# Two attention layers on one core: another split of the mask work between TensorE and ACT for each layer, and another order of the small operations

## The chip, the cores and the metric

The kernel runs on one core of one Trainium2 chip. A core has TensorE (matrix multiply), ACT (activation functions), DVE (vector operations), POOL (general vector operations) and SP, which here only issues transfers. Each has a queue of its own that it works through in order, and they are tied together by semaphores. The metric is the time of one execution on the device, in microseconds.

## The reference

`x` is 16 x 512 x 256, in float32. It goes through two layers of masked attention with 8 heads of 32, each behind a layer norm with a ReLU and each added to `x`:

```
h = maximum(layernorm(x), 0)
x = x + L0(h, adj)       # q, k, v = h @ w_qkv; softmax of q.k / sqrt(32) where adj is not 0;
                         # o = (attn @ v) @ w_proj + b_proj; result o + layernorm(o) * gamma + beta
h = maximum(layernorm(x), 0)
x = x + L1(h, adj)       # q, k, v with biases; scores / sqrt(32) + (1 - adj) * -1e9; softmax;
                         # (attn @ v) @ Wo + bo
```

`adj` is 512 x 512 and symmetric, the same for all batches and heads. The two layers need the same attention, but layer 0 has a second layer norm behind its output projection (on TensorE's result `proj`), and layer 1 has biases on q and k.

## The kernel before

**Units and steps.** One batch element in one layer is a unit: 16 units of layer 0 and then 16 of layer 1. The program is software-pipelined over units. Step `t` computes the scores by key, the exponentials and the first half of the attention product of unit `t` (in the code `t.has(0)`), the row maxima of unit `t+1`, the q/k projection of unit `t+2`, the input layer norm of unit `t+3`, the row sums, normalisation and output projection of unit `t-1`, and in layer 0 the second layer norm of unit `t-2`. The middle steps of each layer are loops of two steps a pass; the first and last ones are written out.

**Quarters.** A step has 8 slots, one for each head, and each slot 4 quarters, one for each tile of 128 keys: 32 quarters, written (slot, quarter). In each quarter TensorE makes one tile of scores by key (line 825) into one of three PSUM banks `score_k`, and one tile of scores by query for the next unit (line 835) into one of two banks `score_q`. ACT takes the exponential of the first (line 570); DVE adds the mask to the second and takes the row maximum (line 638). POOL adds up the exponentials of each head (lines 432 and 436). All other work is hung at chosen quarters, by lists of places such as `QK_AT`, `V_AT`, `OUT_AT` and `CENTRE_AT`, and by places written into the functions `step` (TensorE, ACT) and `work_of` (DVE). An engine does the operations of a quarter in the order of its program, so the lists of all engines together are a hand-made schedule.

**Masks.** Before the scores of a quarter are added into a `score_k` bank, the bank must hold the mask. Either ACT copies it there from `mask_k` (`lay_mask`, line 545, "S"), three quarters ahead and after the exponential that frees the bank; or TensorE does it with a matmul by the identity just ahead of the scores (line 824, "T"). The string `LAID_BY` says which, for quarters 0 to 31 of every unit alike: 20 by ACT and 12 by TensorE.

**The small operations.** `turned_high` and the `ht_lo` operation of DVE split the transposed input of the projections (TensorE turns it at (0,0) and (1,1), line 869). `qk_of` takes the q/k projection, `take_v` the v projection, `take_pv` the attention product (`heads_even`, `heads_odd`, line 539) and line 576 the row sums out of PSUM, all on ACT. `centre` (line 531) is the input layer norm; `unit_of` (line 522) the second layer norm of layer 0, which needs `o_shift` from POOL (line 443). On DVE, `normalise` (line 660) multiplies the heads by the reciprocals of the row sums, which travel through DRAM to be broadcast (`turn_sums`, lines 306 to 313); `scale_0` (line 684) and `finish_0` (line 691) finish layer 0; `take_projection` (lines 669 and 678) takes the output projection (line 916) out of the two `work` banks. These two banks also serve the turns (869 and 908), the q/k and v projections (885 and 900) and the row sums (862), one after the other.

**The last unit.** In its step only the work of units 30 and 31 is left; DVE adds up the exponentials of heads 4 to 7 (`sum_last`, lines 760 and 764).

## Time and profile before

| | |
|---|---|
| median of 3 runs | 1480.45 us (1477.58 to 1480.6) |
| the profiled execution, its own time | 1474.24 us |
| its span, first to last instruction | 1472.4 us |
| busy share: TensorE, ACT, POOL, DVE | 90%, 81%, 78%, 75% |
| two units in layer 0's loop | 88.4 us |
| two units in layer 1's loop | 85.2 us |
| mean granted TensorE clock | 0.98 |

The busy share is the time in which an engine has an instruction in work, as a share of the span. Matmuls are pipelined: each is shown with its full length of some 0.38 us though the next starts 0.22 us behind it. An idle time is put down to the releaser that came last. The chain that ended last goes through TensorE for 53% of the span.

### The profile page before, as it was taken

How to read it: one execution, taken by the hardware profiler on the slowest of the kernel's cores; microseconds unless marked ns; L12 is line 12 of the kernel's file. 1: busy time of each engine (PE TensorE's matmuls, PEld its weight loads, DVE VectorE, ACT ScalarE, POOL GpSimd, SP SyncE). 2: the span in 40 equal slices, each digit the busy share in tenths (PEclk: the TensorE clock that was granted, in tenths of full speed). 3: DMA queues.
4: the chain of work that ended last, by engine and by line, in shares of the span. 5: the costliest groups of instructions: out<-in, count | busy, mean ns of one | idle time of the engine just before them, and what ended most of it. 6: DMA issues, size and time to landing. Idle time of an engine off the chain costs nothing.

```text
span 1472.4 us, 29769 instructions
## 1 busy us (share of the span) xinstructions
PE 1326.0 (90%) x7511; PEld 583.8 (40%) x7511; DVE 1103.8 (75%) x2997; ACT 1191.7 (81%) x2209; POOL 1153.5 (78%) x798
## 2 busy tenths in 40 slices
PE   4899999989999898999999899999999999999974
PEld 2334433434434334434444344444443444444322
DVE  4957888888888887888888777777777777777641
ACT  2489888888888888888988788888888888888780
POOL 4177888889888889888889887778887777887770
PEclk9899999999999999999999999999999999999997
DMA  6223132332232332232333143333233333322111
GB/s 184 60 59 88 49 92 78 89 101 76 73 91 79 88 101 79 70 90 81 88 102 95 41 116 92 93 101 87 64 93 91 86 88 101 101 73 63 56 44 58
DMA packets 104592, 123.61 MB, mean 84 GB/s; under 512 B 20512, under 2 KB 70688, under 8 KB 104480
## 3 DMA queue, kind: packets, MB, share of 16 engines
q1 hardware_dynamic: 104480, 122.47, 30.4%
q14 instruction: 85, 0.70, 0.2%
q8 instruction: 27, 0.44, 0.1%
HBM read 54.01 MB, written 17.30 MB: 48 GB/s over the span
## 4 chain that ended last, share of the span: by engine, by line
PE 53%; issue 17%; POOL 14%; ACT 7%; DVE 5%; DMA 2%; SPq 1%; DVEq 1%; POOLq 0%; ACTq 0%
PE pv L849 10%; PE score_q L835 10%; PE score_k L825 9%; PE work L916 7%; PE work L885 5%; POOL half_sum L432 5%; ACT prob L570 4%; PE score_k L824 3%; PE work L862 3%; POOL prob_sum L436 3%; PE work L900 3%; POOL x_res L450 2%; DVE unused L638 2%; ACT score_k L545 2%; POOL rstd L424 1%
## 5 line engine op out<-in xcount | busy, mean ns | idle before, releaser
L638 DVE CUSTOM_DVE_ANT_0 unused<-score_q,mask_q 128x512 bf16<-128x512 f32 x1024 | 688.2, 683 | 294.9 <-PE score_q L835 267.5
L570 ACT ACTIVATE prob<-score_k 128x512 f32<-128x512 f32 x1024 | 588.7, 590 | 126.8 <-PE score_k L825 124.9
L432 POOL TENSOR_TENSOR half_sum<-prob 128x1024 f32<-128x1024 f32 x252 | 607.8, 2412 | 92.8 <-ACT prob L570 73.0
L825 PE MATMUL score_k<-stack 97*128 97x512 f16 x1024 | 392.8, 385 | 62.6 <-ACT score_k L545 55.3
L436 POOL TENSOR_TENSOR prob_sum<-half_sum 128x512 f32<-128x512 f32 x252 | 337.1, 1338 | 135.9 <-PE work L862 118.6
L835 PE MATMUL score_q<-stack 96*128 96x512 f16 x1024 | 393.0, 384 | 35.2 <-DVE row_max L638 34.4
L545 ACT ACTIVATE score_k<-mask_k 128x512 f32<-128x512 bf16 x640 | 384.9, 602 | 20.2
L849 PE MATMUL pv<-prob,v 128*32 128x512 f32 x2048 | 252.1, 611 | 3.7 <-DVE x_res L669 3.7
L825 PEld LDWEIGHTS score_k<-stack 97*128 97x128 f16 x1024 | 99.3, 97 | 227.8 <-ACT score_k L545 91.9
L835 PEld LDWEIGHTS score_q<-stack 96*128 96x128 f16 x1024 | 100.8, 98 | 158.3 <-DVE row_max L638 75.3
L824 PE MATMUL score_k<-mask_k,ident_b 128*128 128x512 bf16 x384 | 147.0, 383 | 1.7 <-ACT prob L570 1.4
L849 PEld LDWEIGHTS pv<-prob,v 128*32 128x32 f32 x2048 | 54.7, 110 | 134.1 <-issue 130.4
L885 PE MATMUL work<-ht_hi,w_lo 128*128 128x512 f16 x256 | 97.3, 383 | 0.0
L531 ACT ACTIVATE centred<-x_in,shift,rstd 128x256 f32<-128x256 f32 x128 | 75.0, 592 | 22.5 <-POOL shift L443 22.5
L916 PE MATMUL work<-w_o,heads_even 128*128 128x256 f32 x256 | 79.2, 390 | 14.5 <-DVE heads_odd L660 14.5
L506 ACT ACTIVATE qk_parts<-work 128x512 f16<-128x512 f32 x128 | 74.3, 580 | 19.1 <-PE work L885 19.1
L724 DVE SCALAR_TENSOR_TENSOR qk_parts<-work,qk_parts 128x512 f16<-128x512 f32 x128 | 87.6, 685 | 2.2 <-ACT qk_parts L506 2.2
L638 DVE DVE_READ_ACCUMULATOR2_ANT row_max<- 128x1 f32 x1024 | 83.1, 81 | 0.0
L885 PE MATMUL work<-ht_hi,w_hi 128*128 128x512 f16 x256 | 77.6, 384 | 3.3 <-DVE qk_parts L724 1.9
L916 PE MATMUL work<-w_o,heads_odd 128*128 128x256 f32 x256 | 77.1, 383 | 0.0
L885 PE MATMUL work<-ht_lo,w_hi 128*128 128x512 f16 x256 | 76.6, 380 | 0.0
L660 DVE TENSOR_TENSOR heads_even<-heads_even,recip 128x512 f32<-128x512 f32 x32 | 71.8, 2242 | 6.3 <-DMA recip<-recip_rows 6.3
(89 smaller groups left out, 1370.6 us busy)
## 6 DMA issues: line engine op xcount, KB each, us to landing
stack<-qk_parts SPq DMA_DIRECT2D x384, 128.0 KB, 2.4
x_in<-x SPq DMA_DIRECT2D x32, 512.0 KB, 5.8
recip<-recip_rows SPq DMA_DIRECT2D x64, 256.0 KB
x_res<-x SPq DMA_DIRECT2D x32, 512.0 KB, 3.9
x<-x_res SPq DMA_DIRECT2D x16, 512.0 KB, 3.0
out<-x_res SPq DMA_DIRECT2D x16, 512.0 KB, 3.2
prob<-w_qkv SPq DMA_DIRECT2D x2, 768.0 KB, 7.0
prob<-adj SPq DMA_DIRECT2D x1, 1024.0 KB, 7.4
```

The lines of the kernel that those rows point to most:

```text
L432: pool.tensor_tensor(half_sum[:], prob[:, h, 0:2, :], prob[:, h, 2:4, :], ALU.add).then_inc(half_done, 1)
L436: pool.tensor_tensor(prob_sum[:, h, :], half_sum[:, 0, :], half_sum[:, 1, :], ALU.add).then_inc(sum_done, 1)
L545: nc.scalar.activation(score_k[n % K_BANKS][:], mask_k[:, n % TILES, :], ACT.Copy).then_inc(mask_laid, 1)
L570: nc.scalar.activation(prob[:, s, q, :], score_k[(4 * s + q) % K_BANKS][:], ACT.Exp, scale=1.0 / ROOT).then_inc(prob_done, 1)
L638: nc.vector.tensor_tensor_reduce(out=unused[:, q % 2, :], in0=score_q[q % 2][:], in1=mask_q[:, q, :], scale=1.0, scalar=-3.0e38, op0=ALU.a ...
L724: nc.vector.scalar_tensor_tensor(low(m), work[m % 2][:], 1.0 / W_SCALE, high(m), ALU.mult, ALU.subtract).then_inc(qk_lo_done, 1)
L824: nc.tensor.matmul(bank[:], ident_b[:], mask_k[:, q, :], start=True, stop=False)
L825: nc.tensor.matmul(bank[:], k_stack[t.parity(0)][0:STACK + 1, s, PARTS * q:PARTS * (q + 1)], q_stack[t.parity(0)][0:STACK + 1, s, :], star ...
L835: nc.tensor.matmul(score_q[q % 2][:], q_stack[t.parity(1)][0:STACK, s, PARTS * q:PARTS * (q + 1)], k_stack[t.parity(1)][0:STACK, s, :], st ...
L849: last = nc.tensor.matmul(pv[HEAD * j:HEAD * (j + 1), :], v[t.parity(d)][:, k, HEAD * h:HEAD * (h + 1)], prob[:, h, k, :], start=(k == 0), ...
L885: last = nc.tensor.matmul(work[m % 2][:], w[:, k, PARTS * m:PARTS * (m + 1)], ht[:, k, :], start=(n == 0), stop=(n == 5 and not biased))
L916: last = nc.tensor.matmul(dst, heads_of(t, -1, half)[:, PARTS * n:PARTS * (n + 1)], w_o[t.layer(-1)][:, half, :], start=(half == 0), stop= ...
```

## The change

`LAID_BY` becomes three strings: one for layer 0 (16 masks by ACT, 16 by TensorE), one for layer 1 (22 and 10) and one for the very last unit (3 and 29). The two operations of `unit_of` that had one place become four with a place each, `UNIT_AT`. Many other operations move by a quarter or a few, on all of TensorE, ACT and DVE. In layer 1 the copy of the row sums out of PSUM goes from ACT to DVE. The functions `take_v`, `take_pv` and `take_sums` are now shared by both engines; the tables `V_BY_VECTOR`, `PV_BY_VECTOR` and `SUMS_BY_VECTOR` say for each layer which one does it, and only the last has a 1. The core of the diff:

```diff
-QK_AT = ((2, 2), (2, 3), (3, 0), (3, 1), (3, 3), (4, 0), (4, 2), (4, 3))
-QK_HIGH_AT = ((3, 0), (3, 2), (4, 1), (5, 0))
-QK_LOW_AT = ((3, 1), (3, 3), (4, 2), (5, 1))
-V_AT = ((5, 1), (5, 2), (5, 3), (6, 0))
+QK_AT = ((2, 2), (2, 3), (3, 0), (3, 1), (3, 3), (4, 1), (4, 2), (4, 3))
+QK_HIGH_AT = ((3, 0), (3, 3), (4, 1), (5, 0))
+QK_LOW_AT = ((3, 1), (4, 0), (4, 2), (5, 1))
+V_AT = ((5, 0), (5, 2), (5, 3), (6, 0))
 ODD_PV_AT = ((0, 1), (1, 0))
-EVEN_PV_AT = ((5, 0), (6, 1))
+EVEN_PV_AT = ((5, 1), (6, 1))
 SUMS_AT = (2, 0)
-OUT_AT = ((6, 3), (7, 0), (7, 1), (7, 2))
-CENTRE_AT = ((6, 0), (6, 2), (7, 0), (7, 1))
+OUT_AT = ((6, 3), (7, 1), (7, 2), (7, 3))
+CENTRE_AT = ((6, 2), (7, 1), (7, 1), (7, 2))
+UNIT_AT = ((6, 1), (6, 1), (6, 2), (6, 2))
+LAST_UNIT_AT = ((4, 2), (4, 2), (4, 3), (4, 3))
+SCALE_AT = ((6, 1), (6, 3))
+FINISH_AT = ((7, 0), (7, 2))
+ODD_EVICT_AT = (3, 0)
+EVEN_EVICT_AT = (7, 1)
+V_EVICT_AT = ((5, 2), (6, 0))
+SUMS_EVICT_AT = (2, 0)
+PROJECTION_AT = (7, 2)
+TURN_AT = ((0, 0), (1, 2))
+TURN_HIGH_AT = ((0, 1), (1, 2))
+TURN_LOW_AT = ((0, 1), (1, 2))
+ODD_MAX_AT = (0, 3)
+ODD_NEGATE_AT = (1, 0)
+EVEN_MAX_AT = (6, 1)
+EVEN_NEGATE_AT = (6, 2)
+RECIPROCALS_AT = (3, 1)
+NORMALISE_AT = ((5, 1), (6, 0))
+STATS_AT = ((2, 2), (2, 2))
+MOMENTS_AT = (3, 3)
+RESULT_STATS_AT = ((0, 2), (0, 3))
+RESULT_MOMENTS_AT = (1, 2)
+V_BY_VECTOR = (0, 0)
+PV_BY_VECTOR = (0, 0)
+SUMS_BY_VECTOR = (0, 1)
 K_BANKS = 3
...
-LAID_BY = "SSTSTSSS" "STSSTTST" "STSSTSST" "STSSTSST"
+LAID_BY = ('TSSSTSSSTSTSSTTSTTSSTTSTSSSTTTTT', 'SSSTSSSTSSSTSTSSTTSTSSSTSSSTSSST', 'SSSTTTTTTTTTTTTTTTTTTTTTTTTTTTTT')
...
-def laid_by(n):
-
-    return {"S": "scalar", "T": "tensor"}[LAID_BY[n % len(LAID_BY)]]
+def pattern(t):
+
+    return LAID_BY[2 if t.i is None and t.c == UNITS - 1 else t.layer(0)]
+
+
+def laid_by(t, n):
+
+    return {"S": "scalar", "T": "tensor"}[pattern(t)[n]]
+
+
+def masks_laid(t, n):
+
+    first, layer = LAID_BY[0].count("S"), t.layer(0)
+    per = LAID_BY[layer].count("S")
+    return t.count(per, 0, layer * BATCH * (first - per) + pattern(t)[:n + 1].count("S"))
...
+        def take_sums(engine, t):
+
+            need(engine, denom_ready, t.count(1, 0))
+
+            need(engine, heads_done, t.count(2, -1))
+            op = engine.activation(recip[0][:], work[1][:], ACT.Copy) if engine is nc.scalar else engine.tensor_copy(recip[0][:], work[1][:])
+            op.then_inc(sums_out, 1)
+
+        def evictions(engine, t, s, q):
+
+            by_vector = engine is nc.vector
+            if (s, q) in V_EVICT_AT and t.has(1) and by_vector == bool(V_BY_VECTOR[t.layer(1)]):
+                take_v(engine, t, V_EVICT_AT.index((s, q)))
+            if (s, q) == SUMS_EVICT_AT and t.has(-1) and by_vector == bool(SUMS_BY_VECTOR[t.layer(-1)]):
+                take_sums(engine, t)
+            if (s, q) == ODD_EVICT_AT and t.has(-1) and by_vector == bool(PV_BY_VECTOR[t.layer(-1)]):
+                take_pv(engine, t, -1, 1)
+            if (s, q) == EVEN_EVICT_AT and t.has(0) and by_vector == bool(PV_BY_VECTOR[t.layer(0)]):
+                take_pv(engine, t, 0, 0)
...
-            def unit_of(t, k):
+            def unit_of(t, n):
 
                 need(act, o_shift_done, t.count(1, -1))
                 need(act, res_added, t.count(1, -1))
-                for n in (2 * k, 2 * k + 1):
-                    last = nc.scalar.activation(proj[:, n, :], proj[:, n, :], ACT.Identity, bias=o_shift[:, n:n + 1],
-                                                scale=o_rstd[:, n:n + 1])
-                last.then_inc(unit_done, 1)
+                nc.scalar.activation(proj[:, n, :], proj[:, n, :], ACT.Identity, bias=o_shift[:, n:n + 1],
+                                     scale=o_rstd[:, n:n + 1]).then_inc(unit_done, 1)
...
-                need(dve, unit_done, t.count(2, -2, k + 1))
+                need(dve, unit_done, t.count(4, -2, 2 * k + 2))
```

`evictions` is called on ACT behind the mask of a quarter, and on DVE between the row maximum and `work_of`.

The places that were written into the functions before, and where they go:

| operation (engine) | before | after |
|---|---|---|
| second turn of the centred input (TensorE) | (1,1) | (1,2) |
| turn of the odd maxima (TensorE), their negation (DVE) | (0,2), (0,3) | (0,3), (1,0) |
| `ht_lo` (DVE) | (0,2), (1,3) | (0,1), (1,2) |
| eviction of the sums | (2,1), ACT | (2,0), DVE in layer 1 |
| eviction of `heads_odd`, `heads_even` (ACT) | (2,2), (7,0) | (3,0), (7,1) |
| `take_v` (ACT) | (5,3), (6,1), ahead of the exponential | (5,2), (6,0), behind it |
| `unit_of` (ACT), two at a place | (5,1), (5,3) | (6,1), (6,2) |
| `normalise` (DVE) | (5,2), (6,0) | (5,1), (6,0) |
| `finish_0` (DVE) | (7,0), (7,1) | (7,0), (7,2) |
| statistics and moments of the input (DVE) | (2,0), (2,2); (3,0) | (2,2), (2,2); (3,3) |
| statistics and moments of `proj` (DVE) | (0,0), (0,2); (1,0) | (0,2), (0,3); (1,2) |
| reciprocals (DVE) | (3,2) | (3,1) |

## Rows read from the trace of the kernel before

**Rows 1.** The page, part 1: busy time of each engine (share of the span)

```profile
PE 1326.0 (90%) x7511; PEld 583.8 (40%) x7511; DVE 1103.8 (75%) x2997; ACT 1191.7 (81%) x2209; POOL 1153.5 (78%) x798
```

**Rows 2.** Stretches: two units of layer 0, of layer 1; the last unit; its middle

```profile
core 0: us, PE busy (x) PEld busy (x) DVE busy (x) ACT busy (x) POOL busy (x), PEclk, DMA share, GB/s
410.00:498.40 88.40, 80.82 (x465) 35.48 (x464) 73.31 (x198) 75.99 (x142) 76.95 (x55) 1.00 0.31 84
...
981.20:1066.40 85.20, 81.26 (x473) 36.67 (x472) 62.59 (x175) 72.67 (x136) 67.43 (x45) 1.00 0.33 88
...
1403.50:1441.70 38.20, 28.41 (x142) 8.62 (x142) 14.95 (x15) 29.30 (x53) 22.28 (x13) 0.91 0.13 43
...
1412.00:1424.00 12.00, 9.01 (x38) 1.77 (x34) 0.35 (x1) 11.68 (x22) 9.71 (x7) 0.80 0.09 27
```

**Rows 3.** Waits, 410 to 586.8 us, four units of layer 0: us, times, longest

```profile
DVE unused L638 <- PE score_q L835: 24.9, 40, 1.7
...
PE score_k L825 <- ACT score_k L545: 11.3, 12, 1.2
...
PE score_q L835 <- DVE row_max L638: 3.1, 8, 0.8
```

**Rows 4.** Waits, 981.2 to 1151.6 us, four units of layer 1

```profile
PE score_q L835 <- DVE row_max L638: 7.1, 10, 1.4
...
PE score_k L825 <- ACT score_k L545: 0.9, 4, 0.2
```

**Rows 5.** TensorE in order of time: start, us, instruction [idle before <-releaser]

```profile
526.04 0.39 PE L825 MATMUL score_k<-stack 97*128 97x512 f16 x1 [0.66 <-ACT score_k L545]
...
531.78 0.39 PE L825 MATMUL score_k<-stack 97*128 97x512 f16 x1 [1.23 <-ACT score_k L545]
...
539.11 0.39 PE L825 MATMUL score_k<-stack 97*128 97x512 f16 x1 [0.92 <-ACT score_k L545]
...
539.97 0.63 PE L869 MATMUL work<-ident_f,centred 128*128 128x128 f32 x4 [0.25 <-DVE proj L678]
...
1012.40 0.39 PE L835 MATMUL score_q<-stack 96*128 96x512 f16 x1 [0.81 <-DVE row_max L638]
...
1022.56 0.39 PE L825 MATMUL score_k<-stack 97*128 97x512 f16 x1 [0.23 <-ACT score_k L545]
...
1423.38 3.20 PE L849 MATMUL pv<-prob,v 128*32 128x512 f32 x16
```

**Rows 6.** ACT in order of time, layer 0 and the last unit

```profile
523.78 1.09 ACT L522 ACTIVATE proj<-proj,o_shift,o_rstd 128x256 f32<-128x256 f32 x2 [2.22 <-POOL o_shift L443]
...
530.01 0.60 ACT L531 ACTIVATE centred<-x_in,shift,rstd 128x256 f32<-128x256 f32 x1 [0.93 <-POOL shift L443]
...
1411.31 1.06 ACT L570 ACTIVATE prob<-score_k 128x512 f32<-128x512 f32 x2
```

**Rows 7.** DVE in order of time, layer 0 and one row of layer 1

```profile
528.96 0.68 DVE L684 TENSOR_TENSOR proj<-proj,gamma_b 128x512 f32<-128x512 f32 x1
...
532.53 0.69 DVE L638 CUSTOM_DVE_ANT_0 unused<-score_q,mask_q 128x512 bf16<-128x512 f32 x1 [0.94 <-PE score_q L835]
...
534.83 2.10 DVE L691 TENSOR_TENSOR x_res<-x_res,proj 128x512 f32<-128x512 f32 x1
...
539.14 0.68 DVE L678 TENSOR_TENSOR proj<-work,bias_o 128x512 f32<-128x512 f32 x1
...
1008.97 2.76 DVE L660 TENSOR_TENSOR heads_even<-heads_even,recip 128x512 f32<-128x512 f32 x1
```

**Rows 8.** Groups of ACT's instructions, 1403.5 to 1441.7 us: busy us, mean ns

```profile
L545 ACT ACTIVATE score_k<-mask_k 128x512 f32<-128x512 bf16 x18 | 10.8, 602 | 0.6
```

**Rows 9.** The chain that ended last, in order of time: start, us, what

```profile
1411.82 1.85 PE work L862 x16
...
1434.41 0.22 PE score_k L824
...
1454.49 6.79 DMA recip<-recip_rows
```

**Rows 10.** SP's queue in the last unit: the broadcast of the reciprocals

```profile
1419.59 1.13 SPq L313 DMA_DIRECT2D recip<-recip_rows  x2
```

More of the change, by code:

```diff
@@ L571, in step @@
                                                  scale=1.0 / ROOT).then_inc(prob_done, 1)
-                        if (s, q) == (2, 1) and t.has(-1):
-                            need(act, denom_ready, t.count(1, 0))
-                            need(act, heads_done, t.count(2, -1))
-                            nc.scalar.activation(recip[0][:], work[1][:], ACT.Copy).then_inc(sums_out, 1)
                         n = 4 * s + q + K_BANKS
@@ L773, in step @@
                             max_of(t, s, q)
+                        evictions(nc.vector, t, s, q)
                         work_of(t, s, q)
```

89 lines of the change are left out of this document (45 added, 44 removed).

## The prediction

> **What bounds the kernel now.** I first read the page: the span is 1472.4 us and the profiled execution took 1474.24, so 1.8 us lie around the span. TensorE is busy 90% of it, ACT 81%, POOL 78%, DVE 75% [rows 1]. With four engines so close, no share names the bound, so I went to the part that repeats, one pass of each layer's loop (two units), in the table of stretches [rows 2]. Layer 0 takes 88.4 us for two units, with TensorE busy 80.8 of them; layer 1 takes 85.2, with TensorE busy 81.3. ACT has 76.0 and 72.7, POOL 77.0 and 67.4. The reader should see that TensorE comes first in both layers, and that in layer 0 it still stands idle for 3.8 us a unit, in layer 1 for 2.0.
>
> Who makes it idle? The waits over four layer-0 units [rows 3] say: 11.3 us for masks that ACT lays, so 2.83 us a unit, and 3.1 us for row maxima of DVE. Over four layer-1 units [rows 4] it is the other way round: 7.1 us for DVE, 0.9 us for ACT. So the mask split binds in layer 0 alone.
>
> Where in the unit? TensorE's idle spots [rows 5] are ahead of 526.04 (0.66 us), 531.78 (1.23) and 539.11 (0.92). Before the first two, ACT itself stood still [rows 6]: 2.22 us at (5,1) until POOL has o_shift, and 0.93 us at (6,0) until POOL has shift. ACT's queue is in order, so exponentials and masks are held behind these two instructions, the three banks run dry, and TensorE waits. The third spot is the first bank of the next unit, with ACT behind on centring, an eviction and masks. POOL is no bound: busy 38.5 us a unit, it has 5.7 to spare.
>
> **Price of a mask.** On TensorE a mask matmul lies 0.22 us on the chain [rows 9]. On ACT it is 0.60 us [rows 8]. An exponential among its like takes ACT 0.53 us (two in 1.06), a normalisation or centring 0.54 (two in 1.09) [rows 6].
>
> **Layer 0, 16 units.** Masks by ACT fall from 20 to 16.
> (a) ACT loses 4 x 0.60 = 2.4 us of work. The four o-side normalisations move from (5,1) and (5,3) to (6,1) and (6,2), four quarters behind the point where they waited for o_shift, and the first centring from (6,0) to (6,2), so both waits for POOL go. Is ACT then late elsewhere? From (6,1) to (7,3) it has 4 normalisations, 4 centrings and an eviction, 9 x 0.54 = 4.9, and 7 exponentials, 3.7: 8.6 us, with no mask before the last quarter. TensorE needs for these quarters 14 score matmuls and 5 masks at 0.22, one pv at 1.85 (sixteen matmuls of that shape, [rows 9]) and four projection groups at 0.87: 9.5 us. ACT fits, so I take all 2.83 us of waits as gone.
> (b) Four masks more on TensorE: +0.87.
> (c) What is late next is DVE. From the maximum of (6,3) at 532.53 to the end of the first projection take at 539.82 it runs without a gap [rows 7]: 7.3 us. TensorE's turn of the centred tiles at 539.97 already waits 0.25 for it [rows 5]. Without ACT's 0.92 just before, TensorE would be there at 538.80; three new masks (banks 29, 30 and the next unit's 0) lie in this stretch, so 539.45, against a bank free at 539.9: 0.45 us of wait for 0.25. The change also puts DVE's first gamma scaling behind ACT normalisations that now stand in the same quarter. DVE was there at 528.96; ACT, two normalisations later, would be done at about 530.4. DVE idled 0.94 us before 532.53 [rows 7], which hides most of the 1.4. I take +0.5 for it, together +0.7. Bounds: 0 (DVE's idle time hides all) and 2.83 (every wait that ACT gives up is taken by DVE).
> Sum: -2.83 + 0.87 + 0.7 = -1.26 a unit, x 16 = **-20 us**; bounds -31 and +14.
>
> **Layer 1, units 16 to 30.** Masks by ACT rise from 20 to 22: TensorE -0.43 a unit. The heads_even product takes DVE 2.76 us at 1008.97, against 0.68 for a product of that size at 528.96 [rows 7], and TensorE stands 0.81 us at 1012.40 for a maximum behind it [rows 5]. It moves to (5,1), the quarter in which TensorE now does pv for 1.85 us, so that stall should go in the units that have it: 0.4 on average. Against this stands ACT, with 1.2 us more of masks and a sums eviction of about 0.6 less. One more centring (0.54) lies behind (7,0), and TensorE waited 0.23 for a mask at 1022.56 [rows 5]; but the last projection group now stands behind bank 31's scores, which gives ACT 0.87 us more. I charge +0.2. The sums on DVE cost about 0.68, as its take of a full bank at 539.14 [rows 7]; they stand at (2,0), where TensorE is busy 1.85 us with the sums themselves [rows 9] and asks DVE for nothing: no cost. Without that cover they cost their 0.68. Sum -0.6, x 15 = **-9 us**; bounds -12.5 (0.83 a unit) and +5 (no stall goes, and ACT is late by 0.8).
> The Trainium skill (Perfetto Trace Analysis, Identifying the Most-Contended Engine) says that matmul busy time is a poor measure of TensorE's headroom and the busy share of weight loads a better one. Here that share is 36.7 of 85.2 us, which would leave more than half of TensorE free and make the 0.43 worth nothing: -3 us in place of -9. The rows contradict it: TensorE stands still for only 2.0 us a unit, and a mask moves all behind it by 0.22; the measurement decides.
>
> **The last unit.** From 1403.5 to 1441.7 TensorE is busy 28.4 of 38.2 us and ACT 29.3 [rows 2]. Of its masks 18 were laid by ACT in this stretch [rows 8]; of the 32 ACT now keeps the first three. ACT loses 17 x 0.60, some 10 us; TensorE gains 3.7. Not all of it comes out. The start up to the sums (1411.82 [rows 9]) is mostly TensorE's own work, and the output projection waits for the reciprocals' broadcast, issued at 1419.59 [rows 10]. In the tail the same broadcast takes 6.79 us [rows 9], so heads_odd is ready near 1427. TensorE reaches (6,3) near 1428 by ACT's shortened queue. Four groups (3.5), five banks (2.2), an exponential, a head sum on DVE (1.9) and the last take (0.7) follow: 1437 for 1441.7. **-4 us**; bounds -1 and -8.
> The granted clock of 1412 to 1424 is 0.80 [rows 2], a mean of its two levels, and the pv burst at 1423.38 took 3.20 us [rows 5] for the 1.85 of its shape. The Trainium skill (TensorE: Matmul & The Clock Gate, The HAM clock gate) says that an idle TensorE is throttled and activity releases it, and the trace agrees. Masks on TensorE might keep that burst at full clock, 1.3 us more of gain; it is in the bound and not in the sum.
> The other moved quarters reorder a queue and add nothing to it. I cost them at nothing; their cover is the 24.9 us in four units that DVE waits for scores [rows 3], and if it is gone, each of them costs at most the 0.7 us of one DVE instruction.
>
> **Sum.** -20 - 9 - 4 = -33 us on 1474.24: 1441. The median of the runs is 1480.45, 6.2 above the profiled execution; taken off the median, the forecast is **1448 us** (own range 1436 to 1464).
>
> **Rivals.** *All waits go and nothing follows*: -31 - 12.5 - 8 = -51, 1429 us. For it: DVE idles 6.2 us a layer-0 unit [rows 3]. Against it: DVE's unbroken 7.3 us.
> *DVE takes over (slower)*, between (6,1) and (0,0) of layer 0. Its work there stays and is already unbroken; if it lags by all that ACT gives up, TensorE waits as long as before and carries 0.87 us more: +14, layer 1 +0, last unit -2, so +12: 1492 us. It decides from the point where TensorE's waits in a layer-0 unit, 3.8 us now, stay above 2.9. For it: the second x_res addition now stands directly ahead of the projection take, and such an addition took 2.10 us at 534.83 [rows 7]. Against it: the 1.23 us of ACT's wait at 531.78 lie ahead of this chain, and their going moves it forward.
> The Trainium skill (SBUF — State Buffer, SBUF: two separate sides) says that a DVE instruction with two SBUF inputs and a GpSimd instruction shut each other out for their whole length. The trace agrees, with 2.76 us at 1008.97 for a product that takes 0.68 elsewhere.
> *No change*: ACT's nine extras crowd the late quarters, and TensorE waits for it 1.1 us a unit in layer 0 and 0.9 in layer 1: -33 + 18 + 13 = -2, 1478 us.
>
> **Chances.** Forecast 0.61, all waits gone 0.13, no change 0.10, DVE takes over 0.16. About 0.2% (3 us) is what a measurement of this kernel can tell from no change. So faster 0.74, same 0.10, slower 0.16. The range reaches from the first rival past the third and leaves out the far part of the slower one: 1430 to 1482.
>
> **What would show it.** Right: the layer-0 pass near 85.9 us and the layer-1 pass near 84; TensorE's waits for masks in layer 0 down from 2.8 to under 0.5 a unit; no wait of ACT for o_shift; the turn at (0,0) waiting up to about 0.5 us; the last unit's stretch near 34 us. Wrong: TensorE waits more than 2 us a unit for DVE, or for ACT's masks in layer 1.

## The result, and the profile after

The changed kernel takes 1418.7 us (median of four runs, 1418.5 to 1419.6) against 1480.5 for the kernel before (1477.6 to 1482.9): ratio 0.9584, 95% interval 0.9566 to 0.9602. It is 62 us faster where 33 were forecast, and the time lies 11 us below the low end of the stated range of 1430 to 1482. The direction was right and the size was not. The profiled executions differ by 56 us (1474.2 and 1418.5), because that of the kernel before was 6 us faster than its median; every account by stages below is of these two. In one kernel of the experiments (14) one execution of four took 3406 us, and it is left out of that kernel's time.

The page of the changed kernel, parts 1 and 4 (busy time; shares of the chain that ended last):

```profile
PE 1322.8 (93%) x7562; PEld 587.7 (41%) x7562; DVE 1087.3 (77%) x3013; ACT 1152.2 (81%) x2142; POOL 1153.9 (81%) x798
...
PE 74%; issue 8%; DVE 5%; ACT 5%; POOL 4%; DMA 1%; SPq 1%; DVEq 0%; ACTq 0%; POOLq 0%
```

TensorE is the engine to look at [rows 1]. It executes 51 instructions more and is busy 3 us less, in a span that is 56 us shorter. All of the gain is time in which it stood still, and a part of what the page called busy was no work either; that comes back below.

Where the time went is told by SP's stores of finished output rows (timeline of SP's queue: start, us, instruction). The first is the end of layer 0 and of the change of layers, the second the start of the last unit's step, the third its end. Of the kernel before:

```profile
852.99 0.38 SPq L327 DMA_DIRECT2D out<-x_res  x1
...
1403.45 0.38 SPq L327 DMA_DIRECT2D out<-x_res  x1
...
1441.67 0.38 SPq L327 DMA_DIRECT2D out<-x_res  x1
```

And of the changed kernel:

```profile
820.25 0.38 SPq L403 DMA_DIRECT2D out<-x_res  x1
...
1347.03 0.38 SPq L403 DMA_DIRECT2D out<-x_res  x1
...
1385.54 0.38 SPq L403 DMA_DIRECT2D out<-x_res  x1
```

Up to the first store 32.7 us are gained. Of these, 4.9 lie in the start, ahead of the first store of x1 (184.95 us before, 180.06 after), and 27.9 in the 16 steps behind it (forecast 20 for layer 0). The start took 179 to 191 us over the kernels of this study, and it goes with the masks of layer 0: in the seven kernels with the old string there it took 183.7 to 191.1 us, with a granted clock of 0.89 to 0.94 between 60 and 120 us, and in the twelve with the new string 179.3 to 185.0 us, with a clock of 0.97 to 1.00. Over the 13 steps of layer 1 between the first and the second it is 56.4 - 32.7 = 23.7, or 1.82 a unit (forecast 0.6). The last unit's step takes 38.5 us for 38.2, so it gained nothing (forecast 4). In all 4.9 + 27.9 + 23.7 - 0.3 = 56.2.

Stretches of the changed kernel: a pass of layer 0, a later pass of layer 0, a pass of layer 1, the last unit's step. They answer to [rows 2].

```profile
core 0: us, PE busy (x) PEld busy (x) DVE busy (x) ACT busy (x) POOL busy (x), PEclk, DMA share, GB/s
225.60:309.50 83.90, 81.19 (x472) 36.26 (x472) 70.71 (x198) 71.29 (x135) 76.42 (x55) 1.00 0.33 89
...
393.40:479.00 85.60, 82.77 (x472) 36.45 (x472) 70.70 (x198) 71.46 (x135) 76.58 (x55) 0.98 0.32 87
...
942.80:1024.40 81.60, 80.21 (x470) 36.25 (x469) 61.79 (x176) 73.63 (x137) 67.64 (x45) 1.00 0.34 91
...
1347.00:1385.50 38.50, 29.66 (x159) 10.55 (x159) 18.63 (x16) 17.83 (x34) 25.06 (x14) 0.91 0.13 43
```

A pass of layer 0 fell from 88.4 us to 83.9 in two of the loop's five passes, and to 85.4 to 85.6 in the other three, in which the clock falls for a moment (0.98 in the second row). A pass of layer 1 fell from 85.2 to 81.6. The reader should set "sum minus PE busy" beside each: TensorE's idle time fell from 7.6 to 2.7 us in a layer-0 pass and from 3.9 to 1.4 in a layer-1 pass.

Waits of the changed kernel over four layer-0 units (225.6 to 393.4; us, times, longest), for [rows 3]:

```profile
DVE unused L689 <- PE score_q L886: 20.4, 38, 1.0
...
PE score_q L886 <- DVE row_max L689: 3.0, 2, 1.5
...
PE work L920 <- DVE proj L729: 2.5, 4, 0.6
...
ACT centred L596 <- POOL shift L519: 3.9, 4, 1.0
```

And over four layer-1 units (942.8 to 1106.1), for [rows 4]:

```profile
DVE unused L689 <- issue: 6.5, 2, 3.3
...
PE score_q L886 <- DVE row_max L689: 1.4, 2, 0.8
...
PE score_k L876 <- ACT score_k L605: 1.0, 4, 0.2
```

In layer 0 no wait of TensorE for ACT's masks is left (11.3 us before) and none of ACT for o_shift. ACT's wait for shift stays (3.9 us in four units, 3.7 before), against the forecast, but no mask of TensorE's hangs on it any longer. TensorE's waits for maxima come to 3.0 us as before and are not the same ones: 8 of up to 0.8 us became 2 of 1.5, both at the turn of the loop. In layer 1 the waits for DVE's maxima fell from 7.1 us in 10 places to 1.4 in 2, again at the turn of the loop. TensorE in order of time (start, us, instruction, idle before and its releaser): the turn of the centred tiles in layer 0, the turn of the loop in layer 1, and the output projection of the last unit:

```profile
264.96 0.63 PE L920 MATMUL work<-ident_f,centred 128*128 128x128 f32 x4 [0.64 <-DVE proj L729]
...
986.97 0.39 PE L886 MATMUL score_q<-stack 96*128 96x512 f16 x1 [0.61 <-DVE row_max L689]
...
1375.81 1.22 PE L967 MATMUL work<-w_o,heads_even 128*128 128x256 f32 x2 [5.67 <-DVE heads_odd L711]
```

Two things of layer 1 that the prediction had misjudged stand in the kernel before as well. The first is the product of heads_even, here as a group of DVE's instructions over the four layer-1 units of the changed kernel (busy us, mean ns of one):

```profile
L711 DVE TENSOR_TENSOR heads_even<-heads_even,recip 128x512 f32<-128x512 f32 x4 | 3.3, 822 | 0.0
```

In the kernel before, over the four units of [rows 4] and over the four of layer 0 of [rows 3]:

```profile
L660 DVE TENSOR_TENSOR heads_even<-heads_even,recip 128x512 f32<-128x512 f32 x4 | 11.1, 2780 | 0.0
...
L660 DVE TENSOR_TENSOR heads_even<-heads_even,recip 128x512 f32<-128x512 f32 x4 | 9.4, 2347 | 0.0
```

Every one is slow, not one now and then, and in layer 0 too, where the changed kernel has 681 ns. The second is the turn of the loop. Rows of the kernel before in order of time: POOL's addition that starts 0.14 us ahead of the product of [rows 7], DVE's first maximum of a pass, and TensorE behind it:

```profile
1008.83 2.35 POOL L432 TENSOR_TENSOR half_sum<-prob 128x1024 f32<-128x1024 f32 x1
...
1026.16 0.69 DVE L638 CUSTOM_DVE_ANT_0 unused<-score_q,mask_q 128x512 bf16<-128x512 f32 x1 [3.14 <-issue]
...
1026.91 0.39 PE L835 MATMUL score_q<-stack 96*128 96x512 f16 x1 [1.36 <-DVE row_max L638]
```

DVE stands without an instruction for 3.14 us where the loop turns, and TensorE stops 1.36 us behind it. After the change DVE's gap is still there (6.5 us at two turns), but TensorE stops only 0.61. In layer 0 it is the other way round: the stop at the turn was 0.81 us and is 1.5.

### The profile page after: what moved, and what is told of

It is laid out like the page before. It is cut to its first block, busy times and chain, and to the rows that moved or that the text cites. A ratio compares the mean times of both kernels' runs of the same rounds, so it can differ in the third digit from the quotient of the medians.

```text
span 1416.7 us, 29865 instructions
## 1 busy us (share of the span) xinstructions
PE 1322.8 (93%) x7562; PEld 587.7 (41%) x7562; DVE 1087.3 (77%) x3013; ACT 1152.2 (81%) x2142; POOL 1153.9 (81%) x798
## 4 chain that ended last, share of the span: by engine, by line
PE 74%; issue 8%; DVE 5%; ACT 5%; POOL 4%; DMA 1%; SPq 1%; DVEq 0%; ACTq 0%; POOLq 0%
PE pv L900 15%; PE score_k L876 14%; PE score_q L886 13%; PE work L936 10%; PE work L951 5%; PE score_k L875 5%; PE work L967 4%; PE work L913 4%; ACT prob L630 3%; PE work L920 2%; POOL half_sum L508 2%; DVE unused L689 1%; POOL prob_sum L512 1%; DVE x_res L742 1%; PE work L959 1%
## 5 line engine op out<-in xcount | busy, mean ns | idle before, releaser
L630 ACT ACTIVATE prob<-score_k 128x512 f32<-128x512 f32 x1024 | 582.8, 590 | 127.2 <-PE score_k L876 126.1
L508 POOL TENSOR_TENSOR half_sum<-prob 128x1024 f32<-128x1024 f32 x252 | 600.8, 2384 | 61.9 <-ACT prob L630 39.7
L512 POOL TENSOR_TENSOR prob_sum<-half_sum 128x512 f32<-128x512 f32 x252 | 337.2, 1338 | 107.1 <-PE work L913 89.8
L605 ACT ACTIVATE score_k<-mask_k 128x512 f32<-128x512 bf16 x589 | 351.6, 600 | 17.7
L875 PE MATMUL score_k<-mask_k,ident_b 128*128 128x512 bf16 x435 | 165.8, 381 | 2.8 <-ACT prob L630 2.6
L775 DVE SCALAR_TENSOR_TENSOR qk_parts<-work,qk_parts 128x512 f16<-128x512 f32 x128 | 87.8, 686 | 1.9 <-ACT qk_parts L582 1.9
L967 PEld LDWEIGHTS work<-w_o,heads_even 128*128 128x128 f32 x256 | 49.5, 195 | 39.4 <-DVE heads_odd L711 20.7
```

The lines of the kernel that those rows point to most:

```text
L508: pool.tensor_tensor(half_sum[:], prob[:, h, 0:2, :], prob[:, h, 2:4, :], ALU.add).then_inc(half_done, 1)
L512: pool.tensor_tensor(prob_sum[:, h, :], half_sum[:, 0, :], half_sum[:, 1, :], ALU.add).then_inc(sum_done, 1)
L605: nc.scalar.activation(score_k[n % K_BANKS][:], mask_k[:, n % TILES, :], ACT.Copy).then_inc(mask_laid, 1)
L630: nc.scalar.activation(prob[:, s, q, :], score_k[(4 * s + q) % K_BANKS][:], ACT.Exp, scale=1.0 / ROOT).then_inc(prob_done, 1)
L775: nc.vector.scalar_tensor_tensor(low(m), work[m % 2][:], 1.0 / W_SCALE, high(m), ALU.mult, ALU.subtract).then_inc(qk_lo_done, 1)
L875: nc.tensor.matmul(bank[:], ident_b[:], mask_k[:, q, :], start=True, stop=False)
```

## The experiments

Each of the 17 kernels was timed in three rounds beside the kernel before. Ratios are to the kernel before. "Pass" means two units in the steady part of a layer, measured between SP's stores. Where a difference is split by stages, it is that of the profiled executions: the start (up to the first store of x1), layer 0 (16 steps, from there to the first store of the output), layer 1 (the 13 steps behind it) and the last unit's step.

**1. The new mask strings alone.** The changed kernel with every old place, and the sums by ACT:

```
-UNIT_AT = ((6, 1), (6, 1), (6, 2), (6, 2))
+UNIT_AT = ((5, 1), (5, 1), (5, 3), (5, 3))
...
-NORMALISE_AT = ((5, 1), (6, 0))
+NORMALISE_AT = ((5, 2), (6, 0))
...
```

> Everything stands at its place of before, the sums are ACT's; only the three mask strings are new. My theory now (a stall of TensorE costs its idle time and about 0.16 us more for the emptied pipeline, and the waits of ACT for o_shift and shift are what empties the banks in layer 0): the two waits for POOL stay, so layer 0 gains little, from 88.4 to about 87.5 us a pass; layer 1 gains 0.4 a unit at most and keeps its waits for DVE; 1465 us. Rival (the split alone does it, the places are worth little): near 1425. Rival (the split is worth nothing because TensorE has headroom): 1480.

1465.0 us, 0.9889 [0.9863, 0.9915]. The total was met by luck. Layer 0 gained nothing (passes of 88.2, and of 89.7 to 89.8 where the clock falls; 4.5 us lost over its 16 steps), and layer 1 gained 14.1 us (passes of 80.4 to 84.0), which my theory excluded: its product of heads_even takes 0.71 us here.

**2. The new places alone**, with the old mask string everywhere:

```
-LAID_BY = ('TSSSTSSSTSTSSTTSTTSSTTSTSSSTTTTT', 'SSSTSSSTSSSTSTSSTTSTSSSTSSSTSSST', ...)
+LAID_BY = ('SSTSTSSSSTSSTTSTSTSSTSSTSTSSTSST',) * 3
```

> All places and the sums on DVE as in the changed kernel; the mask string of before for all units. My theory: layer 1 has its stalls for DVE removed and pays 0.43 us a unit for two masks more on TensorE, 82.5 us a pass; in layer 0 ACT has 2.4 us more work in a unit in which its small operations are crowded at (6,1) to (7,2), so TensorE waits for masks there, 86 to 87 us a pass in place of 84; 1445 us. Rival (the places do all of it): 1420. Rival (the split does all of it): 1475.

1430.7 us, 0.9666 [0.9645, 0.9688], where I had expected 1445: the places alone bring four fifths of the gain. Passes of 84.5 and 82.6. TensorE's waits over four layer-0 units (230 to 400):

```profile
PE score_k L876 <- ACT score_k L605: 7.0, 8, 0.9
```

With 20 masks by ACT the waits for them fall from 11.3 to 7.0 us, and only the new string takes the rest. In time it brings nothing to the passes here: the five layer-0 passes take 84.5 us each, and those of the changed kernel 83.9 to 85.6, a mean of 84.8.

**3. and 4. The old string in one layer only**, all else as changed (the edit is the same line, in its first or its second entry).

> The changed kernel with layer 0's masks laid as before (20 by ACT), layer 1 and the last unit as changed. My theory: 1.3 us a unit more in layer 0, from waits for masks: 1438 us, TensorE waits for ACT's masks over 2 us a unit. Rival (in layer 0 the places alone freed ACT, and four masks less on TensorE are a gain of 0.87 a unit): 1406.

> The changed kernel with layer 1's masks laid as before (20 by ACT, 12 by TensorE), layer 0 and the last unit as changed. My theory: TensorE is the bound in layer 1 with hardly a wait, so two masks more cost it 0.43 us a unit, 82.5 in place of 81.65 a pass, plus 6.5: 1425 us. Rival (TensorE has headroom and the two masks don't matter): 1419. Rival (ACT is late at the end of a unit with 22 masks, and 20 would free it): 1414.

Old masks in layer 0: 1426.2 us, 0.9636 [0.9619, 0.9653], passes of 84.5. In layer 1: 1429.3 us, 0.9656 [0.9638, 0.9674], passes of 82.6. Given the new places, the strings are worth 7.5 and 10.7 us in the total; I had expected 19 and 6. By stages, 6.2 of the first lie in the start and only 0.6 in layer 0's 16 steps. Of the second 7.6 lie in layer 1, and 4.0 in layer 0, which this edit does not touch: there the clock falls in all five passes, and in the changed kernel in three. So ACT's masks are not what most of layer 0's gain hangs on.

**5. The o-side normalisations and the centring back at their old places:**

```
-CENTRE_AT = ((6, 2), (7, 1), (7, 1), (7, 2))
-UNIT_AT = ((6, 1), (6, 1), (6, 2), (6, 2))
+CENTRE_AT = ((6, 0), (6, 2), (7, 0), (7, 1))
+UNIT_AT = ((5, 1), (5, 1), (5, 3), (5, 3))
```

> The changed kernel, with the second layer norm's four ACT instructions back at (5,1) and (5,3) and the centring at (6,0), (6,2), (7,0), (7,1). My theory: ACT stands 2.2 us for o_shift and 0.9 us for shift again in every layer-0 unit, the banks run dry and TensorE waits for masks: 1.5 us a unit, layer-0 pass near 87.5 us, layer 1 unchanged, 1442 us. Rival (16 masks in place of 20 leave ACT slack enough to take the waits): under 1424.

1436.3 us, 0.9727 [0.9688, 0.9766]: 17.7 us of the gain gone, passes of layer 0 back at 86.9 to 88.5. Layer 1, which I had expected unchanged, gained 3.9 us (passes of 81.0 to 81.2): there the centring's new places cost 0.3 us a unit. Waits over four layer-0 units (230 to 400), in which TensorE waits 3.7 us for ACT besides:

```profile
ACT proj L588 <- POOL o_shift L519: 12.0, 4, 3.0
...
PE score_q L886 <- DVE row_max L689: 5.5, 6, 1.5
```

**6. The same two places alone, on the kernel before:**

> The kernel before with its masks and places, but the four instructions of the second layer norm at (6,1) and (6,2) and the centring at (6,2), (7,1), (7,1), (7,2). My theory: this one edit takes most of layer 0's gain, since it takes both waits of ACT for POOL away: layer-0 pass 85 to 86 us for 88.4, layer 1 unchanged, 1455 to 1460 us. Rival (with 20 masks ACT is crowded at the end of the unit and the gain needs the new split): 1475 to 1480.

1475.5 us, 0.9975 [0.9959, 0.999]. The same edit that is worth 17.7 us when taken out is worth 4 to 5 in the total when put in alone. The wait for o_shift goes, but the waits of TensorE for ACT's masks stay, in fewer and longer stops:

```profile
PE score_k L876 <- ACT score_k L605: 6.6, 4, 1.7
```

ACT's 20 masks now crowd with its extras. The total is what the rival for this run said, but it is not all that the run shows. The layer-0 passes without a fall of the clock take 85.8 to 86.3 us, near my 85 to 86, so in them the places alone bring 1.1 us a unit. Other passes take 87.3 to 87.8, the mean clock of the ten executions is 0.961 to 0.968 (0.973 to 0.980 before), the start takes 191 us for 185, and layer 1 loses 3.2 us. The waits for masks need the places and the split together; the time in layer 0 comes mostly from the places.

**7. The output projection back at (7,0), (7,1), (7,2):**

```
-OUT_AT = ((6, 3), (7, 1), (7, 2), (7, 3))
+OUT_AT = ((6, 3), (7, 0), (7, 1), (7, 2))
```

> The changed kernel, with the output projection's groups at (6,3), (7,0), (7,1), (7,2) as before. My theory: the group at (7,3) is what keeps TensorE at work while DVE turns its loop (3.2 us without an instruction); without it TensorE waits 1.4 us again for a row maximum in each layer-1 pass, in place of 0.6, and ACT has 0.87 us less before the next unit's masks: layer-1 pass 82.5 to 83 us for 81.6, 1428 us. Rival (nothing hangs on it): 1419.

1433.5 us, 0.969 [0.9668, 0.9713]: 14.9 us gone. By stages (12.7 us) 4.2 lie in layer 0, where again all five passes have the fall of the clock, 5.9 in layer 1 and 3.3 in the last unit. Passes of layer 1 take 82.2 to 82.5 for 81.6, and the turn of the loop costs TensorE 1.5 us again (four layer-1 units, 942 to 1106):

```profile
PE score_q L886 <- DVE row_max L689: 2.8, 2, 1.5
```

A projection group, 0.87 us of TensorE work that asks DVE for no maximum, at (7,3) halves TensorE's stop at the turn in layer 1 (1.4 us for 0.7); it explains 0.3 to 0.45 us a unit there, and not all of the 14.9. The prediction named that move only as help for ACT.

**8. The heads_even product back at (5,2)**, with its pv group and the first V block:

```
-NORMALISE_AT = ((5, 1), (6, 0))
+NORMALISE_AT = ((5, 2), (6, 0))
```

> The changed kernel, with heads_even's product back at (5,2), the first even attention product at (5,0) and the v projection at (5,1), (5,2), (5,3), (6,0). My theory: the product of 2.8 us on DVE no longer lies under TensorE's 1.85 us, and every unit of layer 1 has its stall of 0.8 us and 0.16 us of emptied pipeline back: +14 us in layer 1, and up to as much in layer 0, 1435 to 1445. Rival (the masks on ACT already made room, as the mask-only kernel's layer 1 suggests): 1419 to 1422.

1423.5 us, 0.962 [0.9596, 0.9643]: 4.8 us gone, with intervals that just touch, where my theory asked for 16 to 26. By stages 4.2 of them lie in layer 0 and none in layer 1. The product in layer 1 stays short (a mean of 703 ns), though it stands in its old quarter, so the theory that (5,1) gives it cover fell. In layer 0 it is slow again, and once a unit TensorE stops for the maximum behind it. The group over four layer-0 units (230 to 400), and TensorE in one of them:

```profile
L711 DVE TENSOR_TENSOR heads_even<-heads_even,recip 128x512 f32<-128x512 f32 x4 | 8.5, 2136 | 0.0
...
299.68 0.39 PE L886 MATMUL score_q<-stack 96*128 96x512 f16 x1 [0.45 <-DVE row_max L689]
```

The starting times tell the two layers apart. In layer 0 the product starts 0.7 to 0.8 us behind POOL's addition of 2.35 us, and lasts about as long as the rest of it and itself. In layer 1 it starts 0.11 us ahead of such an addition; then it is short, and POOL's addition takes longer:

```profile
977.06 0.70 DVE L711 TENSOR_TENSOR heads_even<-heads_even,recip 128x512 f32<-128x512 f32 x1
...
977.17 2.81 POOL L508 TENSOR_TENSOR half_sum<-prob 128x1024 f32<-128x1024 f32 x1
```

**9. The sums by ACT in both layers** (`SUMS_BY_VECTOR = (0, 0)`).

> The changed kernel, with the row sums taken out of PSUM by ACT in layer 1 too, at the same quarter. My theory: DVE's copy is hidden, and ACT, busy 36.8 of 40.8 us a unit, just has room for 0.6 more: no change within 3 us of 1419. Rival (with 22 masks ACT has none left, and TensorE waits for masks): 0.4 us a unit or more, 1425.

1420.1 us, 0.9606 [0.9579, 0.9634]: the intervals overlap, no difference is shown, as forecast.

**10. The last unit by layer 1's string** in place of its own:

> The changed kernel, with the last unit's masks laid by layer 1's string (22 by ACT) in place of 3. My theory now: in the last unit TensorE stands 5.7 us for heads_odd, which DVE makes behind a sum of exponentials, and the masks were not what bound it; with ACT laying them TensorE comes to that place later and waits less, for the same end: 1419, within 3 us. Rival (the forecast: these masks are worth 4 us): 1423.

1417.0 us, 0.9583 [0.9556, 0.9611]. The last unit's masks on TensorE are worth nothing that shows: the step takes 39.8 us for 38.5, and the tail takes that back. DVE of the changed kernel in order of time shows why:

```profile
1363.47 2.30 DVE L811 TENSOR_TENSOR x_in<-prob 128x1024 f32<-128x1024 f32 x1 [3.04 <-ACT prob L630]
1365.80 1.65 DVE L815 TENSOR_TENSOR prob_sum<-x_in 128x512 f32<-128x512 f32 x1
1367.37 1.77 DVE L711 TENSOR_TENSOR heads_even<-heads_even,recip 128x512 f32<-128x512 f32 x1
1369.06 2.28 DVE L811 TENSOR_TENSOR x_in<-prob 128x1024 f32<-128x1024 f32 x1
1371.38 2.71 DVE L815 TENSOR_TENSOR prob_sum<-x_in 128x512 f32<-128x512 f32 x1
1374.01 1.75 DVE L711 TENSOR_TENSOR heads_odd<-heads_odd,recip 128x512 f32<-128x512 f32 x1
```

From 1363.5 to 1375.8 DVE runs without a gap, and each of these instructions lasts two to four times the 1.22 or 0.69 us that the same shapes take later in the step. Meanwhile POOL is at work with hardly a gap, with sums of other heads and the bias of x_res, up to 1375.2; behind that DVE's times are short. TensorE waits 5.67 us for the last of the six, the product of heads_odd.

**11. In the last unit, the heads_odd product ahead of head 5's sums:**

```
-                if at == NORMALISE_AT[1] and t.has(-1):
+                if at == ((5, 2) if t.i is None and t.c == UNITS - 1 else NORMALISE_AT[1]) and t.has(-1):
```

> The changed kernel, with one edit for the last unit alone: heads_odd's product on DVE at (5,2), ahead of the sum for head 5, in place of (6,0) behind it. My theory: heads_odd is ready 4 to 5 us sooner, as soon as its broadcast lands, and the wait of 5.7 us of TensorE shrinks to about 1; the sums for heads 5 to 7 then come last and give some back: -4 us, 1415. Rival (the broadcast lands only at 1374, so the order is worth nothing): 1419.

1417.9 us, 0.9577 [0.9555, 0.9599]. The step falls from 38.5 to 34.0 us and the wait from 5.67 to:

```profile
1374.57 0.70 PE L967 MATMUL work<-w_o,heads_even 128*128 128x256 f32 x2 [0.71 <-DVE heads_odd L711]
```

But the total does not move beyond the interval, and the profiled span is 1416.8 us for 1416.7. The tail took back 1.3 of the 4.5 us, and the first store of x1 came at 184.01 for 180.06, ahead of all that this edit touches (the granted clock between 60 and 120 us was 0.97 for 1.00). So the wait is explained, and its worth in the total is not shown here; 13 shows it.

**12. No loops.** The changed kernel with all steps written out:

```
-    for t in range(-1, 2):
-        step(Step(t))
-    with engine.Fori(1, change // 2) as i:
-        step(Step(0, i, 0))
-        step(Step(1, i, 0))
...
+    for t in range(-1, UNITS + 1):
+        step(Step(t))
```

> The changed kernel with all steps written out, no loops. My theory: DVE's 2.9 to 3.3 us without an instruction at each of 11 loop turns is the turn's own cost, TensorE waits 1.4 us for it in layer 0 and 0.6 in layer 1, 0.16 more each, and three of the waits in layer 0 are followed by a stretch at half clock worth 1.6 us: 6 x 1.6 + 5 x 0.8 + 3 x 1.6 = 18 us at most, 1401 to 1408 us. Rival (straight code is fetched no faster and stalls elsewhere): 1419 or more.

1400.3 us, 0.9462 [0.9441, 0.9483], a little better than the 1401 that I gave as the most it could bring. Passes of 82.2 and 80.55, and every pass of a layer alike. Over four layer-1 units (900 to 1063) TensorE waits for DVE nowhere:

```profile
PE score_k L866 <- ACT score_k L595: 1.3, 4, 0.3
```

**13. No loops, and the last unit's order of 11:**

> No loops, and heads_odd's product ahead of head 5's sum in the last unit. The last unit's step went from 38.5 to 34.0 us with that edit in the loop version and the tail from 27.4 to 28.7. If this is sound, 1397 us, 3 below the version without loops; if the order's gain is eaten by the tail, 1400.

1395.0 us, 0.9427 [0.94, 0.9453], the fastest version of this study, 5.3 us below the one before it. The intervals of the ratios overlap by a little, but no execution of this kernel (1394.5 to 1395.4) reaches one of 12 (1399.5 to 1401.2). The last step is 34.0 us and the tail 26.9, for 39.7 and 25.5: 4.3 us by DVE's order in the last unit.

**14. to 16. The 2 x 2 without loops.** As the passes with loops differ among themselves, places and masks were separated again on kernels without them: the kernel before, the new masks alone, the new places alone.

> The kernel before with all steps written out. If a good part of the change's gain was that it hides the turn of the loops (the projection group at (7,3) over DVE's turn), the kernel before has more to win here than the changed one's 18 us: 1455 to 1460. Rival (the stalls at the turn were as dear in both): 1462 to 1466.

> The new mask strings at the old places, no loops. With the turns of the loops and the half-clock stretches behind them gone, masks and places can be told apart. If the masks are worth what TensorE's and ACT's rows say without help from the places: 8 to 15 us below the kernel before without loops. Rival (without the new places the split is worth nothing, its gain of 15 us in the loop version being a luckier phase at the turn): the same as the kernel before without loops, within 3 us.

> The new places with the old mask string, no loops. In the loop version places alone gave 50 of 62 us. Expected here: 0.43 us a unit of layer 1 and, by the written-out steps of layer 0 (84.1 us a pair against 82.6), 0.75 a unit of layer 0 above the changed kernel without loops: 1400 + 6.5 + 12 = 1418. Rival (the masks matter only through the half-clock stretches): 1402 to 1408.

| without loops | us | ratio [95%] | pass, layer 0 | pass, layer 1 |
|---|---|---|---|---|
| kernel before | 1466.9 | 0.9908 [0.9873, 0.9944] | 87.27 | 83.97 |
| new masks alone | 1445.0 | 0.9768 [0.974, 0.9795] | 86.83 | 80.50 |
| new places alone | 1424.1 | 0.9619 [0.9592, 0.9646] | 83.53 | 81.87 |
| both (12) | 1400.3 | 0.9462 [0.9441, 0.9483] | 82.18 | 80.55 |

None of the three expectations was met: the kernel before gained 14 us without loops and not 20 or more, so hiding the turn was no large part of the change's gain; the masks alone bring 21.9 us for 8 to 15; the places alone come to 1424 for 1418. The total is nearly additive: -21.9 and -42.9 make -64.8, both together -66.7. By stages it is not (us, with the four kernels with loops ahead):

| | start | layer 0 | layer 1 | last unit |
|---|---|---|---|---|
| kernel before | 185.0 | 668.0 | 550.5 | 38.2 |
| new masks alone (1) | 185.0 | 672.5 | 536.4 | 41.8 |
| new places alone (2) | 183.7 | 642.8 | 532.5 | 38.9 |
| changed kernel | 180.1 | 640.2 | 526.8 | 38.5 |
| without loops: kernel before (14) | 187.4 | 662.5 | 546.4 | 38.3 |
| new masks alone (15) | 181.1 | 662.5 | 525.7 | 39.9 |
| new places alone (16) | 187.3 | 636.3 | 529.1 | 38.8 |
| both (12) | 181.1 | 625.9 | 522.3 | 39.7 |

In layer 0 the new masks alone bring nothing over 16 steps, the places bring 25 to 26 us, and the masks on top of them 2.6 us with loops and 10.4 without. With loops the longer stop at the turn and the falls of the clock behind it use up about the difference, by an estimate from the rows: 5 x 0.7 + 3 x 1.5 = 8.0 us, for 10.4 - 2.6 = 7.8. In layer 1 either removes the same thing: a pass falls from 83.97 to 80.50 by masks, to 81.87 by places, and to 80.55 by both, so behind the masks the places bring nothing, and behind the places the masks still bring 1.3. What they both remove is in the group of heads_even over four layer-1 units, here of the kernel before without loops, and its waits there:

```profile
L650 DVE TENSOR_TENSOR heads_even<-heads_even,recip 128x512 f32<-128x512 f32 x4 | 11.4, 2858 | 0.0
```

```profile
PE score_q L825 <- DVE row_max L628: 5.0, 8, 0.9
```

With the new masks alone, and then with the new places alone:

```profile
L701 DVE TENSOR_TENSOR heads_even<-heads_even,recip 128x512 f32<-128x512 f32 x4 | 2.7, 687 | 0.0
```

```profile
L701 DVE TENSOR_TENSOR heads_even<-heads_even,recip 128x512 f32<-128x512 f32 x4 | 2.7, 682 | 0.0
```

Two layouts give 0.68 us here, and one gives 2.86. In the slow one the product starts 0.04 us behind POOL's addition of 2.35 us (962.85 behind 962.81); in the others it starts 0.7 us ahead of one (new masks), or under POOL's sum of 1.28 us, close to its end (new places). Both together give 0.88 us.

**17. The product one quarter earlier, and nothing else**, on the kernel before without loops:

```
-                if at == (5, 2) and t.has(-1):
+                if at == (5, 1) and t.has(-1):
```

> The kernel before without loops (1466.9 us), with one edit: heads_even's product on DVE at (5,1) in place of (5,2). My theory: the product takes 2.86 us in layer 1 only because it starts just behind the start of POOL's sum of a head, which reads SBUF too and shuts it out; a quarter earlier it meets only POOL's short instructions, takes 0.7 to 1.2 us, and the stall of TensorE of 0.9 us a unit goes: layer-1 pair 84.0 to 82 us, 20 us less in all with what layer 0 gains, 1445 to 1452. Rival (its place under the attention product is what counts, and here that product stays at (5,0)): the product keeps its length and the time its 1467.

1462.8 us, 0.9881 [0.9864, 0.9897]. In layer 1 the product is short and TensorE's waits behind it go from 5.0 us to 1.3 (900 to 1063):

```profile
L650 DVE TENSOR_TENSOR heads_even<-heads_even,recip 128x512 f32<-128x512 f32 x4 | 2.7, 680 | 0.0
```

```profile
PE score_q L825 <- DVE row_max L628: 1.3, 4, 0.3
```

The pass of layer 1 falls from 83.97 to 81.81 us, 1.08 a unit by one moved instruction. By stages layer 1 gains 11.2 us and layer 0 loses 6.5 (passes of 87.6 for 87.3, and up to 89.5 where the clock falls), so the total moved by 4 us where I had expected 20. In layer 0 TensorE waits for ACT's masks, 12 times in four units for 11.6 us without this edit and for 12.3 with it.

## Why the prediction was wrong, step by step

The step that failed is the price of the heads_even stall in layer 1, "0.4 on average", and with it the sum of -0.6 a unit: the 13 steps gave 1.8 each, and moving the product alone takes 1.08 us a unit away (experiment 17). The second is (b) in layer 0, +0.87 a unit charged and +0.19 measured, and the third the -4 of the last unit. The path was named rightly, TensorE's idle time, and the size was wrong.

**(a) ACT's waits in layer 0: right.** All of the 2.83 us a unit for masks went, and the wait for o_shift. The other half of the reasoning was wrong without harm: the wait for shift stayed. Experiments 1, 2 and 6 show that neither places nor split take the waits away alone, and that in time the places bring most of layer 0's gain (25.3 of 27.9 us with loops, 26.2 of 36.6 without).

**(b) Four masks more on TensorE: mis-sized.** Charged 0.87 us a unit, measured 0.19: TensorE's busy time in a pass rose from 80.82 to 81.19, with 7 records more for 8 masks more. The masks were not free, as layer 1 shows, where two fewer are worth 0.5 us a unit (passes of 82.6 and 81.6, experiment 4). What came off is in the records of stopped matmuls. TensorE of the kernel before in order of time, the two ahead of the stop of [rows 5]:

```profile
1010.99 0.38 PE L824 MATMUL score_k<-mask_k,ident_b 128*128 128x512 bf16 x1
1011.21 0.38 PE L825 MATMUL score_k<-stack 97*128 97x512 f16 x1
```

The second starts 0.22 us behind the first, though each is shown with 0.38. Behind the second TensorE stops, and the next starts 1.19 us later, at 1012.40: 0.97 more than the usual 0.22, for an idle time of 0.81. The other 0.16 us of a stop are counted as busy. Four layer-0 units had 24 stops and have 6: 18 x 0.16 / 4 = 0.72 us a unit, for 0.68 missing. That is worked out from rows. Passes at full clock bear it out roughly: with 16 masks by TensorE and as many records of matmuls (464 or 465), its busy time in a layer-0 pass is 80.3, 81.6 and 82.0 us with 2, 8 and 10 stops (experiments 12, 15 and 1), some 0.2 us a stop. The estimate that follows: a stop costs its idle time and 0.16 us more, here.

**(c) What is late next: right in kind.** The turn of the centred tiles waits 0.64 us for DVE (forecast 0.45); four units wait 2.5 us for it where it was 0.8. The moved gamma scaling cost nothing that the waits show. 0.4 in place of 0.7. So layer 0 gave 2.25 us a unit in its two clean passes, for 1.26, and 1.45 in the other three. What (c) left out is the turn of the loop: its stop grew from 0.8 to 1.5 us a pass and is followed by the fall of the clock in three passes. Without loops the same 16 steps gain 36.6 us for 27.9.

**Layer 1: the step that failed outright.** The prediction put the heads_even stall at "0.4 on average", for units that have it, and explained its going by TensorE's pv at (5,1). All four products in the stretch were slow (mean 2780 ns), and the cause was not a lack of cover but the meeting with POOL; experiments 8 and 14 to 17 show it. The same product was slow in layer 0 too (2347 ns), which the prediction did not look at; experiment 8 puts 4.2 us on it there. The row with 2.76 us and the row with 0.68 both stood in [rows 7], and the rule for it was cited, as a remark under a rival: it should have been followed to the starting times. The turn of the loop was the second omission: 1.36 us behind 3.14 of DVE's, per two units, fell to 0.61 by the group at (7,3) (experiment 7). The +0.2 for ACT does not show in its waits (0.9 us in four units before, 1.0 after), but experiment 5 shows the centring's new places to cost 0.3 us a unit. Together TensorE's idle time fell by 1.28 us a unit and its busy time by 0.53 (two masks fewer, and stops gone as under (b)): 1.8 for 0.6.

**The last unit: -4 became 0.** The step that failed is "heads_odd is ready near 1427" by the broadcast alone. It left out DVE's own queue, in which the sums of heads 4 and 5 stand ahead of that product and are stretched by POOL. Experiment 10 shows the masks worth nothing, experiment 11 that DVE's order sets the wait, and experiment 13 against 12 that this order is worth 4 to 5 us.

**The sums on DVE, and the other quarters.** Nothing, as forecast (experiment 9), for the sums. "The other moved quarters add nothing" held for the queues' work, but two of them carried a hidden price: the product's start, 1.08 us a unit of layer 1 by itself (experiment 17), and the projection at (7,3), some 0.3 a unit (experiment 7), beside 0.5 for the masks.

**The rivals.** "All waits go and nothing follows" was nearest, with 1429, by its number; waits for DVE did follow in layer 0, and its 8 us for the last unit did not come. Its cap of 0.83 us a unit for layer 1 shows that the bound itself was too narrow: it was the 0.43 of the masks and the 0.4 of the stall, and not the idle time of 2.0 us a unit that [rows 2] give.

## What to carry to other kernels

When a matmul engine is the bound, price each stall by the distance between starts on both sides of it, and take the bound of a gain from the engine's whole idle time in a pass, not from the stalls that the change is meant for. Where DVE and POOL both work on SBUF, set their starting times side by side: whether an instruction falls just behind a long one of the other decides its price, and any move in the unit can shift that. Take places and splits apart in all four combinations, and once without loops, before crediting either. Compare stage by stage: several totals here hid a gain in one layer behind a loss in another, or behind a lower clock in a stretch that the edit had not touched.

## What the runs showed of the hardware

**DVE against POOL.** The same product of 128x512 elements takes 0.68 us alone and 2.76 to 2.86 just behind POOL's addition of 2.35 us. That is about the rest of the addition and the product itself: (2.35 - 0.14) + 0.68 = 2.89, for the 2.76 of the row at 1008.97. Later starts cost less: 0.72 us behind the addition it takes 2.18 us (experiment 8, layer 0, 296.83 behind 296.11). When DVE starts first, by 0.11 us, POOL pays: 2.81 us for 2.35. The Trainium skill (SBUF — State Buffer, SBUF: two separate sides) says that a DVE instruction with two inputs in SBUF and a GpSimd (POOL) instruction that reads SBUF exclude each other for whole instructions, and that the one that starts first goes first; the trace agrees.

**The turn of a loop.** DVE has 2.4 to 3.4 us without an instruction at each turn, and TensorE stands still for up to 1.5 us of it. Written out, the changed kernel is 18 us faster and the kernel before 14, with nothing else altered.

**A lower clock right behind such a turn.** In three of the five layer-0 passes of the changed kernel the clock falls for some us, here at 396 to 400, just behind a stop of 1.44 us that ends at 394.62:

```profile
396.00:400.00 4.00, 4.00 (x19) 0.70 (x17) 3.10 (x11) 1.69 (x3) 3.84 (x3) 0.57 0.76 198
```

A granted clock of 0.57 is near the lower of the two levels, 1.2 GHz, and the record shows TensorE busy in all of the 4 us, with 19 matmuls, while the 4 us behind hold 29. Such a pass takes 1.5 us more. The stop alone does not do it. At the same place of the clean pass ahead of it, behind a stop of 1.45 us that ends at 310.70, the clock stays up:

```profile
312.00:316.00 4.00, 4.00 (x28) 1.45 (x28) 3.73 (x12) 2.37 (x4) 3.84 (x3) 1.00 0.90 194
```

The DMA engines do not tell the two apart, with 0.76 there and 0.90 here. With the same layer 0 as in the changed kernel, all five passes have the fall in experiment 4, three in 9 and 11, and one in 10; with the old masks in layer 0 none has it in 2 and 3. Without loops such stretches are absent from the changed kernel's layer-0 passes, but experiment 17, without loops too, has them (0.71 at 276 to 280). Why one pass has them and another not stays open. They also go with the spread of the times: of 41 executions of the kernel before, those with a mean clock of 0.980 took 1475.0 to 1476.5 us, and those with 0.973 took 1482.9 and 1483.3.
